# AdaLN transformer block: one first transfer with identity, vector and two x tiles, later loads held behind it, first weights rounded on ScalarE, two transposes one chunk later

### What is the reference?

```python
mod = (silu(c) @ wmod).reshape(4, 6, 1, 256)
sa, ca, ga, sb, cb, gb = (mod[:, i] for i in range(6))
ga, gb = ((2 * (g >= 0) - 1) * maximum(abs(g), 0.25) for g in (ga, gb))
h = layernorm(x) * (1 + ca) + sa
q, k, v = heads(h @ Wq), heads(h @ Wk), heads(h @ Wv)
mask = (abs(qpos - kpos) < 32) | (qpos < 16) | (kpos < 16)
attn = softmax(where(mask, q @ k.T * 128 ** -0.5, -inf))
x = x + ga * (merge(attn @ v) @ Wo)
h = layernorm(x) * (1 + cb) + sb
x = x + gb * ((silu(h @ w_gate.T) * (h @ w_up.T)) @ w_down.T)
```

### What was edited?

Identity, the vector c and the first two x tiles become one transfer, out of one array in memory. The sync engine waits for it before it issues the load of the first q and k weights; the order of the loads behind it changes, and wmod is laid out in three contiguous thirds. For the first pair ScalarE makes the rounded copy of the q and k weights, and GpSimd only the rest. The transposes of the row tiles 4, 5 and 6, 7, and ScalarE's work on them, move from behind chunks 3 and 4 to behind chunks 4 and 5.

```diff
-        x_sb = sb("x_sb", [P, NT, D])
-        cT_sb = sb("cT_sb", [P, KT, B])
-        wmod_sb = sb("wmod_sb", [P, KT, 6 * D])
+        x_all = sb("x_all", [P, HEAD + NT * D])
+        ident, cT_row = x_all[:, 0:P], x_all[:, P:HEAD]
+        x_sb = x_all[:, HEAD:HEAD + NT * D].rearrange("p (t d) -> p t d", t=NT)
+        wmod_sb = sb("wmod_sb", [P, 3, KT, 2 * D])
         mask_sb = sb("mask_sb", [P, REACH + S])
-        ident = sb("ident", [P, P])
...
-            load_x(0, slice(0, 2))
-            load_x(1, slice(2, 4))
-            sp.dma_start(ident[:, :], identity).then_inc(ident_in, 16)
+            load_x(0, 0, HEAD + 2 * D)
+            load_x(1, HEAD + 2 * D, HEAD + 4 * D)
+            sp.wait_ge(x_in[0], 16)
             load_qk(0)
-            sp.dma_start(wmod_sb[:, :, 2 * D:4 * D], wmod[:, :, 2 * D:4 * D]).then_inc(wmod_in[1], 16)
+            load_x(2, HEAD + 4 * D, HEAD + NT * D)
+            load_wmod(1)
             load_v(0)
-            load_x(2, slice(4, NT))
-            sp.dma_start(wmod_sb[:, :, 4 * D:6 * D], wmod[:, :, 4 * D:6 * D]).then_inc(wmod_in[2], 16)
             sp.dma_start(mask_sb[:, :], mask).then_inc(mask_in, 16)
+            load_wmod(2)
             load_o(0)
             load_ffn(0)
...
+            def first_qk_lo(head):
+
+                pool.wait_ge(wqk_rounded, head + 1)
+                pool.tensor_tensor(wqk[1][:, head, :, :, :].rearrange("p a k n -> p (a k n)"), wqk_raw[:, head, :],
+                                   f(wqk[0][:, head, :, :, :].rearrange("p a k n -> p (a k n)")), ALU.subtract)\
+                    .then_inc(wqk_split, 1)
+
             pool.wait_ge(z_ready, 2)
-            pool.wait_ge(wqk_in, 16)
-            split_qk(0, 0, 1)
-            split_qk(0, 1, 2)
+            first_qk_lo(0)
+            pool.wait_ge(hT_ready, 2)
+            first_qk_lo(1)
             pool.wait_ge(wv_in, 16)
-            split_v(0, 3)
+            split_v(0, 1)
             clamp_gate(0)
-            pool.wait_ge(hT_ready, 2)
             h_lo(2)
             h_lo(3)
...
             for i in range(CHUNKS):
                 chunk(i, 0, 0, i)
-                if i == 4:
-                    pe.wait_ge(mod_copied, 1)
-                if i in (3, 4):
-                    transpose_rows(0, i - 1)
+                if i in (4, 5):
+                    transpose_rows(0, i - 2)
...
                     if first_pair and i == 0:
-                        pe.wait_ge(modT_ready, 1)
+                        pe.wait_ge(mod_copied, 1)
                         modulation(2, bank[7])
                         pe.wait_ge(hT_ready, B)
...
-            act.dma_start(cT_sb[:, :, :], cT).then_inc(c_in, 16)
-            act.dma_start(wmod_sb[:, :, 0:2 * D], wmod[:, :, 0:2 * D]).then_inc(wmod_in[0], 16)
-            act.wait_ge(c_in, 16)
-            act.activation(silu_c[:, 0, :], cT_sb[:, :, :].rearrange("p k b -> p (k b)"), ACT.Exp, scale=-1.0)\
+            act.dma_start(wmod_sb[:, 0, :, :], wmod[:, 0, :, :]).then_inc(wmod_in[0], 16)
+            act.wait_ge(x_in[0], 16)
+            act.activation(silu_c[:, 0, :], cT_row, ACT.Exp, scale=-1.0)\
                .then_inc(exp_c, 1)
...
+            def round_first_qk(head):
+
+                act.activation(wqk[0][:, head, :, :, :].rearrange("p a k n -> p (a k n)"), wqk_raw[:, head, :],
+                               ACT.Copy).then_inc(wqk_rounded, 1)
+
+            act.wait_ge(wqk_in, 16)
+            round_first_qk(0)
             modulate_half(0)
             modulate_half(1)
+            round_first_qk(1)
             copy_modulation(1, bank[7])
...
             for i in range(CHUNKS):
                 chunk_copy(i, 0, i)
-                if i in (3, 4):
-                    modulate(0, i - 1)
+                if i in (4, 5):
+                    modulate(0, i - 2)
```

More of the change, by code:

```diff
@@ L57, with adaln_block_kernel @@
 PAIR_W = 2 * 2 * KT * DH + KT * 2 * DH + 2 * D
-def adaln_block_kernel(nc, x, wattn, wffn, cT, wmod, mask, identity, out):
+HEAD = P + KT * B
+def adaln_block_kernel(nc, x, wattn, wffn, wmod, mask, out):
     ctx = ExitStack()
@@ L112, in adaln_block_kernel @@
         acc = sb("acc", [P, NT, D])
-        tanh_g = wmod_sb[:, 0, 0:2 * HALF].rearrange("p (r n) -> p r n", r=2)
-        gated = wmod_sb[:, 1, 0:2 * HALF].rearrange("p (r n) -> p r n", r=2)
+        tanh_g, gated = wmod_sb[:, 0, :, :], wmod_sb[:, 1, :, :]
         def z_rows(layer, t):
@@ L121, in z_rows @@
                 return acc[:, t, :]
-            return wmod_sb[:, t // 2 % 2, 2 * HALF + t % 2 * D:2 * HALF + (t % 2 + 1) * D]
+            return wmod_sb[:, 2, t // 2 % 2, t % 2 * D:(t % 2 + 1) * D]
         def gated_slot(part, g):
@@ L150, in adaln_block_kernel @@
         x_in = [sem(f"x_in{i}") for i in range(3)]
-        ident_in, mask_in, c_in = sem("ident_in"), sem("mask_in"), sem("c_in")
+        mask_in = sem("mask_in")
         wmod_in = [sem(f"wmod_in{i}") for i in range(3)]
@@ L167, in adaln_block_kernel @@
         zeros, acc_zero = sem("zeros"), sem("acc_zero")
-        wqk_split = sem("wqk_split")
+        wqk_split, wqk_rounded = sem("wqk_split"), sem("wqk_rounded")
         wv_split, wo_split = sem("wv_split"), sem("wo_split")
@@ L200, in _, with load_x, load_wmod @@
         def _(sp):
-            def load_x(n, tiles):
-                sp.dma_start(x_sb[:, tiles, :], x[:, tiles, :]).then_inc(x_in[n], 16)
+            def load_x(n, start, end):
+                sp.dma_start(x_all[:, start:end], x[:, start:end]).then_inc(x_in[n], 16)
+            def load_wmod(third):
+                sp.dma_start(wmod_sb[:, third, :, :], wmod[:, third, :, :]).then_inc(wmod_in[third], 16)
             def load(pair, raw, start, width, arrived):
@@ L343, in pair_of_heads @@
             def pair_of_heads(pair, first_pair, last_pair):
-                base = pair * per_pair + 3
+                base = pair * per_pair + 1
                 first_chunk = 2 * CHUNKS * pair
@@ L409, in modulation_T @@
                         for k in range(KT):
-                            last = pe.matmul(ps[:, at:at + B], wmod_sb[:, k, q * D + m * P:q * D + (m + 1) * P],
+                            last = pe.matmul(ps[:, at:at + B], wmod_sb[:, 0, k, q * D + m * P:q * D + (m + 1) * P],
                                              sc[:, k, :], start=(k == 0), stop=(k == KT - 1))
@@ L417, in modulation @@
                 for k in range(KT):
-                    last = pe.matmul(ps[0:B, :], sc[:, k, :], wmod_sb[:, k, third * 2 * D:(third + 1) * 2 * D],
+                    last = pe.matmul(ps[0:B, :], sc[:, k, :], wmod_sb[:, third, k, :],
                                      start=(k == 0), stop=(k == KT - 1))
@@ L441, in _ @@
             modulation_T(bank[7])
-            pe.wait_ge(ident_in, 16)
             transpose_rows(0, 0)
@@ L829, in _ @@
             link(dve.reciprocal(silu_c[:, 0, :], silu_c[:, 1, :]))
-            dve.tensor_tensor(silu_c[:, 2, :], silu_c[:, 0, :], cT_sb[:, :, :].rearrange("p k b -> p (k b)"),
-                              ALU.mult).then_inc(silu_ready, 1)
+            dve.tensor_tensor(silu_c[:, 2, :], silu_c[:, 0, :], cT_row, ALU.mult).then_inc(silu_ready, 1)
             ln_stats(2, 2, {2: x_in[1]})
@@ L1026 @@
     order = _np.array(token_order())
-    x = a["attn_hidden_states"][:, order, :].reshape(NT, P, D).transpose(1, 0, 2)
+    x = a["attn_hidden_states"][:, order, :].reshape(NT, P, D).transpose(1, 0, 2).reshape(P, -1)
+    cT = by_partition(a["c"].T).reshape(P, -1)
+    x = _np.concatenate([_np.eye(P, dtype=_np.float32), cT, x], axis=1)
+    wmod = by_partition(a["wmod"]).reshape(P, KT, 3, 2 * D).transpose(0, 2, 1, 3)
     q, k = order[:, None], order[None, :]
@@ L1035 @@
     nc = _bacc.Bacc("TRN2", target_bir_lowering=False, num_devices=1)
-    named = [("x", x), ("wattn", wattn), ("wffn", wffn), ("cT", by_partition(a["c"].T)),
-             ("wmod", by_partition(a["wmod"])), ("mask", mask), ("identity", _np.eye(P, dtype=_np.float32))]
+    named = [("x", x), ("wattn", wattn), ("wffn", wffn), ("wmod", wmod), ("mask", mask)]
     arrays, args = {}, []
```

### What did one profiled run look like?

How to read it: one execution, slowest core, us unless ns; L and a number is a source line. 1 busy time by engine, 2 the same in 40 slices (tenths; PEclk the granted TensorE clock), 3 DMA queues, 4 the chain that set the end, 5 groups by cost and what they waited for, 6 DMA issues and landing times.

```text
span 399.6 us, 8584 instructions
## 1 busy us (share of the span) xinstructions
PE 383.1 (96%) x2812; PEld 358.2 (90%) x2812; DVE 256.5 (64%) x812; ACT 199.5 (50%) x538; POOL 190.0 (48%) x282
## 2 busy tenths in 40 slices
PE   1989999999999999999999999999999699999996
PEld 1668999999998999999999999899999599999996
DVE  4775766666666666666666666666777857752543
ACT  1356555555555555556555555656555434242420
POOL 0668752565255436624553564256347455322340
PEclk9999999999999999999999999999999789999999
DMA  7610024000300110030003000200100000000001
GB/s 246 214 57 1 27 80 148 2 26 2 119 0 26 48 70 26 0 118 0 26 0 118 0 26 8 110 26 0 39 2 1 2 0 2 2 27 2 28 1 54
DMA packets 7616, 16.82 MB, mean 42 GB/s; under 512 B 932, under 2 KB 2220, under 8 KB 7468
## 3 DMA queue, kind: packets, MB, share of 16 engines
q1 hardware_dynamic: 7024, 14.97, 11.5%
q10 hardware_dynamic: 572, 1.59, 1.1%
HBM read 15.50 MB, written 1.06 MB: 41 GB/s over the span
## 4 chain that ended last, share of the span: by engine, by line
PE 92%; DVE 4%; DMA 2%; ACT 1%; issue 1%; ACTq 0%; DVEq 0%
PE bank L195 28%; PE bank L196 27%; PE bank L197 27%; DMA wmod_sb<-in_wmod 2%; PE bank L493 2%; PE bank L496 2%; PE bank L494 2%; PE bank L495 2%; PE bank L436 1%; PE bank L410 1%; DVE hT_lo L814 1%; DVE root L796 0%; PE bank L418 0%; DVE acc L807 0%; DVE root L797 0%
## 5 line engine op out<-in xcount | busy, mean ns | idle before, releaser
L686 ACT ACTIVATE prob<-prob,nmax 128x176 f32<-128x176 f32 (+1 forms) x128 | 59.9, 469 | 88.9 <-DVE nmax L871 88.9
L284 POOL TENSOR_TENSOR prob<-prob,rinv 128x176 f32<-128x176 f32 x64 | 30.7, 479 | 132.9 <-DVE rinv L879 132.9
L885 DVE TENSOR_TENSOR pT_lo<-bank,pT_hi 128x432 fp32r<-128x432 f32 x64 | 38.9, 607 | 30.4 <-ACT pT_hi L692 30.4
L195 PE MATMUL bank<-hT_hi,wqk_hi 128*128 128x512 f32 x128 | 53.6, 418 | 0.1
L196 PE MATMUL bank<-hT_lo,wqk_hi 128*128 128x512 f32 x128 | 50.2, 392 | 0.0
L197 PE MATMUL bank<-hT_hi,wqk_lo 128*128 128x512 f32 x128 | 50.0, 391 | 0.0
L859 DVE TENSOR_TENSOR qkT_lo<-bank,qkT_hi 128x512 fp32r<-128x512 f32 x64 | 43.7, 683 | 6.5 <-ACT qkT_hi L679 6.5
L692 ACT ACTIVATE pT_hi<-bank 128x432 fp32r<-128x432 f32 x64 | 33.8, 528 | 25.0 <-PE bank L496 25.0
L871 DVE CUSTOM_DVE_ANT_0 prob<-bank,mask_sb 128x176 f32<-128x176 f32 (+1 forms) x128 | 43.6, 378 | 0.1
L679 ACT ACTIVATE qkT_hi<-bank 128x512 fp32r<-128x512 f32 x64 | 38.1, 595 | 10.3 <-PE bank L197 10.3
L879 DVE RECIPROCAL rinv<-rsum 128x2 f32<-128x2 f32 x64 | 10.6, 166 | 46.7 <-ACT prob L686 46.6
(11 more groups left out here) (118 smaller groups left out, 1215.7 us busy)
## 6 DMA issues: line engine op xcount, KB each, us to landing
wqk_raw<-in_wattn SPq DMA_DIRECT2D x8, 512.0 KB, 4.8
wffn_raw<-in_wffn SPq DMA_DIRECT2D x8, 384.0 KB, 3.2
wv_raw<-in_wattn SPq DMA_DIRECT2D x8, 256.0 KB, 4.9
wo_raw<-in_wattn SPq DMA_DIRECT2D x8, 256.0 KB, 2.7
wmod_sb<-in_wmod SPq DMA_DIRECT2D x2, 512.0 KB, 8.8
gates_bc<-gates_scratch ACTq DMA_DIRECT2D x1, 1024.0 KB, 4.8
out<-acc SPq DMA_DIRECT2D x8, 128.0 KB, 2.0
x_sb<-in_x SPq DMA_DIRECT2D x2, 256.0 KB, 4.7
```

The source lines that it names most:

```text
L195: pe.matmul(psum, a_hi, b_hi, start=first, stop=False)
L284: pool.tensor_tensor(prob[:, r, 0, 0:REACH], prob[:, r, 0, 0:REACH], rinv[:, r, 0:1].broadcast_to([P, REACH]), ALU.mult)
L686: act.activation(p, p, ACT.Exp, bias=nmax[:, i % 2, t:t + 1], scale=-1.0, accum_out=rsum[:, i % 2, t:t + 1]).then_inc(exp_done, 1)
L885: dve.tensor_tensor(lo, pT_bank[:, 0:S + REACH], f(hi), ALU.subtract).then_inc(pT_lo, 1)
```

### What were the times without the change?

| what | value |
|---|---|
| median of 3 runs | 401.25 us (400.11 to 402.22) |
| the profiled execution | 401.41 us, span 399.6 us, granted clock 0.991 |
| TensorE busy | 383.1 us, 96% of the span |
| VectorE, ScalarE, GpSimd busy | 256.5, 199.5, 190.0 us |
| TensorE in the chain that ended last | 92% |
| HBM read and written | 15.50 and 1.06 MB |

### Faster or slower?

About level: a run takes 0.3% more time than it did.

The changed kernel took 404.05 us (median of 13 runs, 402.79 to 404.83); the kernel before, in as many runs, took 402.45 (400.11 to 404.57). The ratio is 1.003, interval 1.0015 to 1.0044: by it the kernel became slower by 1.2 us, 0.6 to 1.8; the two medians lie 1.6 us apart. The 401.25 that the prediction started from was the median of three runs and lies 1.2 us under the median of thirteen.

A forecast was written before the change was run, and what follows sets the result against it. TensorE was taken to bound the kernel from about 24 us to the end. About 1.3 us of delay less about 0.7 us gained put it some 0.5 us above 401.25, at 401.7 us, range 400.0 to 403.1.

The forecast's parts named there:

- One chunk later they fill no idle time and cost TensorE 0.44 us, and TensorE then waits over 1 us for hT_lo: Moved transposes of the first 40 us: 0.44 us more on TensorE, its 0.8 us to spare becoming a wait over 1 us.
- ScalarE's last rounding and GpSimd's last subtraction: Before attention: ScalarE's rounding starts about 2.3 us later against the first chunk, GpSimd's subtraction ends about 2 us later.
- About 1.3 us of the delay survives after the slack: From GpSimd's last subtraction to transposes at 37.63: GpSimd works without a gap until 36.91, leaving about 1.3 us of delay.
- The opening gives about 0.7 us: Kernel start: wmod's third lands near 6.5, modulation is copied by 11.1, the first chunk moves earlier; gain about 0.7 us.
- its rival: Small early transfers save 2 us, ScalarE's rounding frees VectorE; kernel ends near 399.8 us; chance of over 0.5% faster 0.13.
- the forecast's own +0.5: Whole kernel: about 1.3 us of surviving delay less the early gain, so it ends some 0.5 us later.

### Why the kernel got slower: the direction was right, the size and the range were not

**The main cause is that two groups of transposes were put behind the next chunk.** The first of them used to fill idle time of TensorE while it waited for VectorE, and both feed a row of work on ScalarE and GpSimd that now ends 2 us later. Moved alone into the kernel before, they made 404.07 us of 402.41 (1.0036 times, 1.0015 to 1.0056). Put back in the changed kernel, all else kept, they gave 401.89 us (0.9984 times, 0.9966 to 1.0001), where the changed kernel had 1.003. In the traces the stretch from the first chunk to the second transposes of probabilities (those of the second attention unit) takes 20.2 to 20.5 us with the transposes early and 22.3 to 22.6 with them late.

**"One chunk later they fill no idle time and cost TensorE 0.44 us, and TensorE then waits over 1 us for hT_lo": right in kind, the wait a little smaller.** hT_lo is the low part of the modulated rows, GpSimd's last subtraction before the attention. TensorE did not wait for it before and waits 0.85 us now; the chunk behind it starts 1.28 us later against the first chunk, about 0.4 of it from the transposes. ScalarE's last rounding and GpSimd's last subtraction came 2.05 us later; the forecast was about 2.

**"About 1.3 us of the delay survives after the slack": wrong, it was 2.0.** This is the step that failed. GpSimd's row of work (clear acc, the array that sums the attention output; normalise the first unit's probabilities; clamp the gate; normalise the second unit's) ends at 36.91 in the kernel before, and the forecast gave it 0.7 us of slack up to transposes at 37.63. Those are the transposes of the modulation's rows, another instruction. The transposes that need GpSimd's second result began at 37.02, so the slack was 0.11 us, and the delay went through almost whole, to 38.93 and 38.99. The forecast also passed over the first result of that row: it had 0.30 us of slack (32.16 to 32.46), and in the changed kernel TensorE waits for it, 0.30 us, at 34.27. With GpSimd's clearing of acc (1.81 us) put behind both results, that wait went and the second transposes stood 0.56 us closer to the first chunk. So of the 1.9 to 2.0 us, some 0.6 are GpSimd's row, and 1.3 had arisen before it: about 0.4 for the transposes and 0.9 for the wait for hT_lo.

**"The opening gives about 0.7 us": right on average, hidden in the first pair of traces.** wmod no longer decides, and the four wide products of the modulation start 0.76 us sooner. But in every profile they start at the lower of TensorE's two rates. One opening gave 3.48, 3.49, 3.13 and 2.92 us in four profiles; the old one gave 2.51, 3.57 and 3.53. Four products of the same shape at 28 us take 1.88, so 3.57 is the lower rate throughout (1.2 GHz against 2.4), and the shorter times are a rise on the way. The granted clock of the profile does not show this: it reads 1.00 in the opening, where only the length of equal products tells the level.

The first chunk began at 16.62, 16.42, 16.20 and 15.96 with the new opening, mean 16.30, and at 16.55, 17.11 and 17.41 with the old, mean 17.02: 0.7 us apart, with a scatter of as much inside each group. What sets the moment of the rise is not shown. If it does not depend on the start of the products, an earlier start is spent at half rate, and an estimate from 3.57 and 1.88 us leaves only half of the 0.7. That idle time in front of the transposes is the cause is refuted: with it filled the kernel took 1.005 times the kernel before, and a kernel without any had 3.57. A second gain of the opening was in the forecast only as part of its rival: with the weights rounded on ScalarE, VectorE's two hT_lo subtractions end at 15.65 instead of 16.50. With the old opening the first chunk could therefore not start much before 16.5; now it started at 15.96 in one profile.

The Trainium skill, page TensorE: Matmul & The Clock Gate, section What's actually happening, says that the slow state is the default and that the transition point varies between runs, by 500 ns either way, because the hardware's watching does not start with the kernel. The profiles agree that the lower rate comes first. Their spread is wider than the page's: the products' lengths put the rise, as an estimate, between 15.3 and more than 17.2 us. That the reason is the page's no run here shows.

**A term put at nothing: the place of the tiles costs 0.5 us.** The change lets identity, vector and x share one tile. That alone, with nothing else changed, made the products of 512 columns 2 ns longer (394 against 392) and the stretch from the first pair's last unit to the eighth's first, 60 to 288 us, take 227.8 us instead of 227.3. So most of the opening's gain is given back in the loop, where nothing was edited.

**The sum, by the traces:** -0.7 (opening) + 2.0 (transposes) + 0.5 (tiles) = +1.8 us, at the upper edge of the measured 0.6 to 1.8. The transposes put back leave -0.2, inside the measured -1.4 to 0.0. With half of the opening's gain the first sum would be 2.2, outside the interval.

**The range, 400.0 to 403.1, failed for another reason as well.** The forecast of 401.7 us stood on 401.25, the median of three runs, and the range's upper end lies only 1.85 us above that. Thirteen runs of the kernel before gave 402.45, and single runs went from 400.1 to 404.6. From that base the forecast's own +0.5 gives 402.9, and the slack and the tiles make up about the 1.1 us from there to 404.05. A good part of the scatter is the tail: from the last attention unit to the end the traces took 81.0 to 83.0 us, with a stretch at the halved clock of 6.8 us in seven profiles and of 3.4 in the one that took 81.0. Of 29 timed runs of the kernel before, the six with a mean granted clock of 0.986 or 0.987 had a median of 404.1 us, and the sixteen at 0.991 one of 402.2. The first two profiles lie 3.4 us apart and the medians 1.6: the tail gives 0.8 of the difference, and the scatter of the opening another 0.8.

**Left open:** with GpSimd's clearing put later the timed kernel was 1.6 us faster than the changed one, of which the trace accounts for 0.6. Half of its runs had the higher mean granted clock of 0.996, and the other half were only 0.7 us faster than the changed kernel. Whether the kernel's length moves the place of the slow stretch in a regular way was not tried. Nor is it known why the place of the tiles acts on these products.

### What carries over to other kernels?

Work that fills a wait on the critical engine is free where it stands; before it is moved, ask which instruction of which other engine it feeds, and follow that row of work to the next wait for it. Slack is the distance to the first instruction that waits for the result, so check in the source that the row taken from the trace is that instruction. Follow every result of that row, not only the last. An effect of 1 us in 400 is not read from two profiles: measure it between two mileposts inside the trace, and time each half of the change alone.

### What did the runs show of the hardware that was not expected?

- Four fp32 products of 512 columns, behind one and the same opening program, took 2.92 to 3.49 us. Four of the same shape at 28 us took 1.88. The granted clock read 1.00 each time. In the kernel where they took 3.57, TensorE had been issuing products without a pause since 8.04 us, and those that ended at 17.18 still ran at the lower rate.
- Placing identity, vector and x side by side made other tiles' 512-column products 394 ns instead of 392, and the stretch between 60 and 288 us 0.5 us longer (0.09 us a pair), in all six profiles with the new place against both with the old.
- Some 2.5 us without work at the end of attention, and sparse work behind them, were followed by a stretch at 0.50 of the clock. It began 2.5 to 5.2 us after the work had run out, and lasted 6.8 us in seven profiles and 3.4 in one.
- VectorE's two hT_lo subtractions of 128x512 took 1.89 us together while GpSimd was splitting weights, and 0.68 and 0.69 us in the changed kernel, where GpSimd stood idle from 13.4 to 15.7.
